# First expert layer and first attention: the low parts of the weights move to GpSimd, the copy of the turned probabilities to ScalarE

**Profile.** The page is one execution under the profiler, slowest core; times in us unless marked ns, Lnnn a source line. Parts: engine busy times, 40 slices in busy tenths (PEclk is TensorE's granted clock), DMA queues, the critical chain, the costliest instruction groups (busy, mean ns, idle before and its releaser), DMA issues. The chain is left out here.

```text
span 1332.4 us, 17141 instructions
## 1 busy us (share of the span) xinstructions
PE 1217.4 (91%) x5994; PEld 850.7 (64%) x5994; DVE 974.4 (73%) x1915; ACT 629.6 (47%) x1489; POOL 527.1 (40%) x424
## 2 busy tenths in 40 slices
PE   6988999999899889999899989999999977599997
PEld 2445556565567765333488857888888833268876
DVE  8888888887879987944535435999999959963355
ACT  3276666665565546345154415444444426043343
POOL 1068676775612322510163322555555410405520
PEclk9999999999989999999799989999999989799999
DMA  2132122211011113100644321111011000011111
GB/s 96 39 81 51 43 64 56 49 39 36 14 49 40 32 32 116 66 0 0 223 146 176 143 75 59 33 32 33 32 33 33 4 9 31 0 49 56 40 29 63
DMA packets 31508, 73.43 MB, mean 55 GB/s; under 512 B 5394, under 2 KB 15123, under 8 KB 28736
## 3 DMA queue, kind: packets, MB, share of 16 engines
q1 hardware_dynamic: 28848, 67.44, 16.3%
q0 software_dynamic: 1536, 3.86, 0.9%
q10 hardware_dynamic: 1040, 1.05, 0.2%
HBM read 55.89 MB, written 6.29 MB: 47 GB/s over the span
## 5 line engine op out<-in xcount | busy, mean ns | idle before, releaser
L179 POOL TENSOR_TENSOR sums<-scans 128x512 f32<-128x512 f32 x56 | 80.7, 1441 | 310.1 <-DVE scans L162 246.0
L636 ACT ACTIVATE probs<-ps_s,stats 128x256 f32<-128x256 f32 (+1 forms) x256 | 104.4, 421 | 58.0 <-DVE stats L737 56.5
L574 POOL TENSOR_TENSOR probs<-probs,stats 128x512 f32<-128x512 f32 x64 | 66.9, 1045 | 108.8 <-DVE stats L743 108.8
L199 DVE RECIPROCAL sums<-sums 128x256 f32<-128x256 f32 x56 | 98.1, 1752 | 1.8
L737 DVE CUSTOM_DVE_ANT_0 ps_s<-ps_s,mask 128x256 f32<-128x256 f32 (+1 forms) x256 | 82.9, 385 | 7.3 <-PE ps_s L877 7.1
L184 POOL TENSOR_TENSOR sums<-sums,terms 128x512 f32<-128x512 f32 x56 | 76.9, 1374 | 4.4
L2078 PE MATMUL K_ps_kvp<-K_wqkv_hi,K_xin_hi 128*128 128x256 f32 x256 | 75.2, 294 | 0.0
L1063 POOL TENSOR_TENSOR L3hid<-L3hid,L3sig 128x1024 f32<-128x1024 f32 x17 | 46.1, 2720 | 70.3 <-DVE L3hid L1189 37.8
L853 PE MATMUL ps_p<-xin,wkvq 128*128 128x512 f32 x144 | 70.3, 611 | 2.9 <-DVE xin L272 1.5
L2078 PE MATMUL K_ps_kvp<-K_wqkv_lo,K_xin_hi 128*128 128x256 f32 x256 | 72.7, 284 | 0.0
L2078 PE MATMUL K_ps_kvp<-K_wqkv_hi,K_xin_lo 128*128 128x256 f32 x256 | 72.7, 284 | 0.0
(11 more groups left out here) (422 smaller groups left out, 3577.3 us busy)
## 6 DMA issues: line engine op xcount, KB each, us to landing
E_fc<-l_fc_dram SPq DMA_DIRECT2D x16, 1024.0 KB, 7.4
qswap<-qraw SPq DMA_DIRECT2D x60, 128.0 KB, 2.3
K_wqkv<-l_wqkv_dram SPq DMA_DIRECT2D x16, 384.0 KB, 3.2
L3wgu<-L_w_dram SPq DMA_DIRECT2D x17, 256.0 KB, 2.6
L0wgu<-L_w_dram SPq DMA_DIRECT2D x14, 256.0 KB, 2.7
L3wdn<-L_w_dram SPq DMA_DIRECT2D x17, 128.0 KB, 2.0
wkvq<-w_l0a_dram SPq DMA_DIRECT2D x4, 512.0 KB, 4.0
wo<-w_l0a_dram SPq DMA_DIRECT2D x4, 512.0 KB, 3.6
```

Of the source, the lines that this page charges most:

```text
L179: pstep.mark(pool.tensor_tensor(sums[:, k, :, :], scans[:, k, :, 0, :], scans[:, k, :, 1, :], ALU.add))
L199: dstep.mark(dve.reciprocal(den, den))
L574: pool.tensor_tensor(p1, p1, rs[:, 0:2].unsqueeze(2).to_broadcast([P, 2, T]), ALU.mult)
L636: ins = act.activation(dst[:, i % 2, :], src[:, i % 2, :], ACT.Exp, bias=stats[:, g % 4, 4 + i:5 + i], scale=-1.0, accum_out=stats[:, g % ...
```

**Old kernel.**

- time, median of three runs: 1334.68 us
- profiled execution, its own time: 1334.48 us
- its span: 1332.4 us
- busy: TensorE (products): 1217.4 us, 91%
- busy: VectorE: 974.4 us, 73%
- busy: ScalarE: 629.6 us, 47%
- busy: GpSimd: 527.1 us, 40%
- first attention's steps, in the span: about 75 to 370 us
- first expert layer, gate and up: about 382 to 472 us
- first expert layer, down: about 472 to 518 us

**Computes.**

```python
x = x + attn(cond(x, fside, fside, w, u, cond_512), Wq, bq, ...)       # first attention
x = x + experts(cond2(x, fside, fside, w, u, cond_512), gate_w, ...)   # first expert layer
...
# cond: num and den are a forward and a backward scan plus a bonus term;
# base = sigmoid(r) * num / max(den, 1e-8)

# attention: 32 heads of 64, 8 of keys and values, 256 tokens, causal
a = softmax(where(causal, q k^T * scale * key_weights, -inf))
o = einsum('bkgst,bktd->bkgsd', a, v);  out = o @ Wo.T + bo

# experts: 8 of width 176, two chosen, and a shared one of width 352
g = einsum('td,edh->teh', xf, w_gate)
u = einsum('td,edh->teh', xf, w_up)
h = silu(g) * u
out = einsum('teh,ehd,te->td', h, w_down, combine)
sh = silu(xf @ shw_gate) * (xf @ shw_up) @ shw_down
out = out + sigmoid(xf @ shgate_w) * sh
```

**Change tried.** In the first expert layer (`more` is true for this one alone), GpSimd subtracts the low parts of the gate and up weights from chunk 2 on, and the low parts of all down weights from chunk 1 on, under a new semaphore `w_lo`; the last piece's three sums are put after chunks 4, 5 and 6 of the down weights. In attention, one ScalarE instruction copies both banks of turned probabilities, and VectorE's copy is gone with its semaphore. The last expert layer keeps its order.

```diff
 def pt_evac(g):                                        # ScalarE, attention
     act.wait_ge(s["pt_ready"], g + 1)
-    act.activation(probT[:, g % 2, 1, :], ps_t[:, 1, 0:384], ACT.Identity).then_inc(s["pt_act"], 1)
+    act.activation(probT[:, g % 2, :, :], ps_t[:, :, 0:384], ACT.Identity).then_inc(s["pt_act"], 1)
...
-def pt_evac(g):                                        # VectorE, attention
-    dve.wait_ge(s["pt_ready"], g + 1)
-    dve.tensor_copy(probT[:, g % 2, 0, :], ps_t[:, 0, 0:384]).then_inc(s["pt_dve"], 1)
...
 # sync engine, expert layer: loads of down weights
     after(sp, "dn_lo", 2 * ch - 4)
+    if more:
+        after(sp, "w_lo", ch - 2)
...
 # GpSimd, expert layer
+def gu_split(ch):
+    k = ch % 2
+    after(pool, "gu_hi", ch + 1)
+    pool.tensor_tensor(wgu_lo[:, k, :], wgu[:, k, :], wgu_hi[:, k, :], ALU.subtract).then_inc(s["gu_lo"], 1)
+
+def dn_split(ch):
+    k = ch % 2
+    after(pool, "dn_hi", 2 * ch - 1)
+    pool.tensor_tensor(wdn_lo[:, k, :], wdn[:, k, :], wdn_hi[:, k, :], ALU.subtract).then_inc(s["w_lo"], 1)
+
 for ch in range(NCH):
+    if more and 0 < ch < NCH - 1:
+        gu_split(ch + 1)
     if more and ch % 2 == 0:
         piece_pool(pool, l + 1, ch // 2, ch // 2 % 2)
...
 if more:
-    piece_pool(pool, l + 1, NP - 1, (NP - 1) % 2)
+    for ch in range(1, NCH):
+        dn_split(ch)
+        if ch in (4, 5, 6):
+            piece_sum(pool, l + 1, NP - 1, (NP - 1) % 2, ch - 4)
...
 # VectorE, expert layer, down
-if h == 0:
+if h == 0 and not more:
     dve.tensor_tensor(wdn_lo[:, k, :], wdn[:, k, :], wdn_hi[:, k, :], ALU.subtract)
...
 # VectorE, expert layer, gate and up
-if h == 0 and ch + 1 < NCH:
+if h == 0 and ch + 1 < NCH and (ch == 0 or not more):
     gu_split(ch + 1)
...
 # TensorE, expert layer, down
+if more:
+    after(pe, "w_lo", ch)
```

More of the change, by code:

```diff
@@ L440, in stage_l0_attn @@
             names = ("w_wo ld_rope proj_done proj_evac s_ready max_ready exp_done recip_ready norm_done "
-                     "pt_ready pt_dve pt_act o_ready o_evac wo_done wo_added rope_done t1_ready swap_k swap_q_even "
+                     "pt_ready pt_act o_ready o_evac wo_done wo_added rope_done t1_ready swap_k swap_q_even "
                      "swap_q_odd swap_k_first swap_q_first cols_ready bias_added").split()
@@ L778, in _ @@
                             recip(g - 1)
-                        if g >= 3:
-                            pt_evac(g - 3)
                         if g == 1:
@@ L819, in _ @@
                                 piece_scan(dve, *next_piece(NP - 1), step)
-                pt_evac(ALL - 3)
                 recip(ALL - 1)
-                pt_evac(ALL - 2)
-                pt_evac(ALL - 1)
                 piece_finish(dve, *next_piece(NP - 1))
@@ L882, in turn @@
                     pe.wait_ge(s["norm_done"], g + 1)
-                    need(pe, s["pt_dve"], g)
                     need(pe, s["pt_act"], g)
@@ L896, in weigh @@
                         pe.wait_ge(s["proj_evac"], len(START) if c == 0 else order[c, "v1"] + 1)
-                    pe.wait_ge(s["pt_dve"], g + 1)
                     pe.wait_ge(s["pt_act"], g + 1)
@@ L996, in build_program @@
     moe_names = ("ld_gate router_done shared_ready comb_ready rows_done rows_ready gu_done silu_done prod_ready "
-                 "hid_ready down_done gu0 gu1 dn0 dn1 x_hi x_lo gu_hi gu_lo dn_hi dn_lo").split()
+                 "hid_ready down_done gu0 gu1 dn0 dn1 x_hi x_lo gu_hi gu_lo dn_hi dn_lo w_lo").split()
     moe_sems = {n: sem("moe_" + n) for n in moe_names}
@@ L1289, in stage_moe @@
             left.update(ld_gate=32, gu_done=2 * NCH, silu_done=2 * NCH, prod_ready=2 * NCH, hid_ready=NCH, down_done=NCH)
+            left.update(w_lo=NCH - 1 if more else 0)
             left.update(x_hi=2, x_lo=2, gu_hi=NCH, gu_lo=NCH, dn_hi=2 * NCH - 2, dn_lo=2 * NCH - 2)
```

**After the run.** The kernel now needs 2.3% more time.

The changed kernel takes 1364.7 us (median of four runs, 1361.32 to 1368.54); the kernel before took 1334.06 us in the same comparison. The ratio is 1.0226, with a 95% interval of 1.0198 to 1.0254: 30.6 us slower. The forecast was 1347 us, with a range that ended at 1362.

The account below looks back on a forecast made before the run. VectorE was taken to set the pace of gate and up, with GpSimd's queue delaying low parts after the change. 1334.7 + 13 (five pairs) - 1 (down) - 2 (attention), with 2 for the clock: 1347 us, 8 in 10 between 1334 and 1362.

Parts of the forecast that it names:

- what bounds the layer: Gate and up, first expert layer: VectorE sets the pace; two chunks take 12.36 us, not TensorE's 10.9.
- the queue: Gate and up: GpSimd's low part of chunk c+2 stands behind three sums of piece c/2; five pairs, +13 us.
- the size of a pair, "about 15 us": Gate and up: two chunks take about 15 us after the change, against 12.36 before.
- start of chunk c+1 to the first sum: Gate and up pair: sums start 4.1 us after chunk c+1 does, read from before the change (428.91 to 432.99).
- the three sums: Gate and up pair: GpSimd's sums of one piece last 3.7 us (420.63 to 424.35).
- subtraction and hand-overs: Gate and up pair: about 1.5 us for GpSimd's subtraction, as the first sum, and 0.2 us for hand-overs.
- the chunk behind the gap itself: Gate and up pair: chunk c+2 itself takes 5.44 us on TensorE.
- 2 us aside for all five: Gate and up: 2 us added for TensorE's clock, which may fall in the gaps of some 4 us.
- taken alone that gives up to 8 us: Gate and up: taking the 0.66 us subtraction from VectorE for twelve chunks gives up to 8 us.
- strongest way to a faster end, 1324 us: Gate and up: VectorE's scans finish some 4 us earlier, queue costs nothing, chunks run at 5.44 us; faster: chance 0.08.
- the down part, -1 us: First expert layer's down part: GpSimd keeps up and VectorE loses 13 small subtractions, -1 us.
- attention, -2 us: Attention: VectorE loses 64 copies, ScalarE's get longer; TensorE waited only 1.7 us for VectorE's copies; -2 us by estimate.

**Why the prediction was wrong.**

**Right: what bounds the layer, and the queue.** The forecast said that VectorE sets the pace of gate and up, that GpSimd works in program order, and that the low part for every second chunk would stand behind three sums whose scans come late. So it was: TensorE waited 24.2 us for GpSimd's low parts in five gaps of up to 4.9 us, and with only the order on GpSimd exchanged the wait was 0.4 us and the kernel took 1337.7 us instead of 1364.7. The place in GpSimd's queue is the main cause: 27 us of the 30.6, the clock's share included. In the five pairs of chunks, which lost 28.2 us, the wait itself is 19.0 us and the clock that falls in it 9.2 us.

**Wrong: the size of a pair, "about 15 us".** The forecast added a pair of chunks up from four terms. It took 17.97 us on average, 28.2 us more for five pairs where 13 were forecast. One pair of the changed kernel, from 432.56 to 450.08, shows the terms:

| term of the sum | forecast | measured |
|---|---|---|
| start of chunk c+1 to the first sum | 4.1 | 4.88 (439.58 to 444.46) |
| the three sums | 3.7 | 3.32 (444.46 to 447.78) |
| subtraction and hand-overs | 1.7 | 2.30 (447.78 to 450.08) |
| the chunk behind the gap itself | 5.44 | 7.02 (432.56 to 439.58) |
| together | 14.9 | 17.52 |

The largest miss is the last term: after each gap TensorE ran at the lower of its two clock levels, 0.50 of the full speed, so that a chunk that needs 5.44 us took 7.02 (7.0 to 8.4 us in the five). The forecast set 2 us aside for all five, without working them out. With five products that nobody reads in each gap, which kept the clock at 1.00 and left the wait as it was, the kernel took 1356.9 us instead of 1364.7: 7.8 us. The Trainium skill, in "TensorE: Matmul & The Clock Gate" (Part 1, what is actually happening), says that the throttled clock is the default state and that activity releases it; the trace agrees, with 1.00 into each gap, 0.50 at the restart, and 1.00 again 3 to 6 us after it. The pairs are 17.5 to 18.6 us long, and 16.1 us with the clock kept at 1.00.

The first term was read from a restart that VectorE had itself held back by 1.2 us. Without VectorE's delay chunk c+1 starts at once, but the activation that the scans wait behind does not come earlier: ScalarE loads its table twice around one exponential (1.28, 0.42 and 1.28 us) and begins at 440.68, 1.1 us after the chunk. Counted from the end of chunk c, the first sum began 5.3 us later before and 4.9 us later after. A lead measured from a late event is too short once that event comes early.

The third term was taken from another instruction of that shape, as about 1.5 us (the rows that the forecast read have 1.59 and 1.60). The subtraction takes 2.24 or 2.25 us when it begins during VectorE's weighing, as the one that TensorE waits for does in every pair; the next one, beside VectorE's reciprocal, takes 1.27 us.

**Wrong: "taken alone that gives up to 8 us".** That was the forecast for taking the subtractions from VectorE. With the sums moved behind the low part the queue cost 0.4 us, and still the kernel took 1337.7 us, a ratio of 1.0016 (1.0001 to 1.003) to before. A pair of chunks takes 12.03 us against 12.34, 1.5 us in five pairs, for VectorE is full as ever: its weighing of the products, half of which now runs into GpSimd's subtractions, went from a mean of 1503 to 1797 ns. With GpSimd's subtraction cut to 64 of 512 columns (the other low parts left out) it went back to 1483 ns, and five pairs took 58.2 us instead of 60.2. The forecast's strongest way to a faster end, 1324 us, rested on this gain as well, and it was not there. The Trainium skill, in "SBUF — State Buffer" (Who interferes with whom), says that a VectorE instruction with both inputs in SBUF contends with a GpSimd instruction that reads SBUF; the trace agrees: in the kernel with the sums moved, the weighing takes 1.22 us with GpSimd idle and 1.78 to 2.01 us beside it, and the products, with one input in PSUM, 0.65 to 0.69 us in both.

**Wrong in sign, and small: the down part, -1 us.** The forecast was that GpSimd keeps up and VectorE is relieved of 13 small subtractions. It took 48.2 us instead of 46.1 in the changed kernel, with a mean granted clock of 0.96 there, and 47.5 us, with the clock at 1.00 as before, in the kernel that has the gate and up subtractions back on VectorE. GpSimd does not keep up: 256 columns took 0.73 to 1.71 us where VectorE needed 0.42, and TensorE waited 1.8 to 3.4 us for them, in two gaps. In that kernel all of the change but gate and up remains, and the ratio to before is 1.0027 (1.0012 to 1.0042), so that the rest of the change gave nothing that the times show.

**Right: attention, -2 us.** It took 313.9 us instead of 316.4, and TensorE's wait for VectorE's copy (1.7 us) became one of 0.2 us for ScalarE's, though ScalarE's copy went from 0.49 to 0.81 us. Five of the six traces with the one copy have 313.8 to 313.9 us; the sixth, of the kernel with the gate and up subtractions back, has 315.6 us, with the clock at 0.50 for 6.8 us of it instead of 3.4. The forecast called its -2 us an estimate and did not work it out; what makes up the 2.5 us beyond that wait was not taken apart, and no kernel had this part of the change alone.

The measured time lies above the range, which ended at 1362. The wait and the clock stood in the sum as two separate terms, of 13 and 2 us; they were 19.0 and 9.2 us, and they go together, for the gaps that cost the wait are those after which the clock is down.

**What to carry to other kernels.**

Before work is moved to an idle engine, look at what stands ahead of it in that engine's program order and when that is released: the instruction that feeds the bottleneck belongs in front of one that waits late for something else. If the move opens a gap on TensorE, price the gap together with the products behind it at half the clock: here 9.2 us on top of 19.0. And price the work taken from VectorE net of what its other instructions then wait for GpSimd's: here 6.8 us removed left 1.5 us.

**What the runs showed of the hardware.**

TensorE's clock stayed at 1.00 through waits of up to 1.4 us in these pairs before, and fell to 0.50 in each of the five with waits of 4.6 to 4.9 us. The fall came between 2.9 us ahead of the restart and the restart itself, and the full clock was back 3 to 6 us after the restart. In the layers behind the change, the same instructions took 807.0 to 812.9 us in seven traces, longer where the clock was down for longer (61.4 to 68.3 us).

A product of 128x512 in full-precision float shows as two records, and five such products filled 4.45 us. GpSimd's subtraction of 128x512 takes 1.27 us and VectorE's 0.68.

VectorE's weighing (two inputs in SBUF) and GpSimd's sums and subtractions did not share time in these pairs: whichever began second waited for the first. A weighing takes 1.22 us; begun during an instruction of GpSimd it ended 1.08 to 1.09 us after that one, up to 2.01 us in all. GpSimd's subtraction, begun during a weighing, ended 1.12 to 1.15 us after it, up to 2.28 us in all.
